# Cross-attention and feed-forward layer on one core: variance of x1 by sums and squares, paired exponentials, eight x buffers, and another order on every engine

### What does this kernel compute?

```python
x = x + xattn(layernorm(x), ctx, ctx, mask, ...)   # one head of width 16, softmax over 64 keys, tiled 16 times, times Wo
x = x + ffn(layernorm(x), w1, b1, w2, b2)          # 256 -> 1024 -> 256, exact GELU

def layernorm(x):  m = mean(x); v = var(x); return (x - m) / sqrt(v + 1e-5)
def xattn(q, ctx): scores = qh @ kh.T / 4; scores[mask] = -1e9; return tile(softmax(scores) @ vh) @ Wo
def ffn(x):        h = gelu(x @ binarize(w1).T + b1); return h @ binarize(w2).T + b2
def binarize(w):   return mean(abs(w), axis=1) * sign(w)
```

### What was edited?

Six things change. The mean and variance of x1 no longer come from bn_stats: `residual` on DVE also leaves the sum of each row of x1, `means` scales it by -1/256, ACT squares x1 less its mean and leaves the sum of the squares (`squares`), and `norm(b, 1)` on POOL scales that sum; its own `nmean` operation is gone. The exponentials of two batches are made one behind the other, with four buffers for scores and exponentials in place of two. x has eight buffers in place of six. The loads of the setup are in another order (Wk and Wq first, the context later). Two norms of x more stand ahead of the loop (of batches 4 and 5). The pieces in every engine's list and step are in another order.

```diff
-    NX = 6
+    NX = 8
+    NE = 4
 # def norm(b, n), POOL
-                pool.wait_ge(stats[n], val(b, 1, 1))
-                nc.gpsimd.tensor_scalar(vare[n][:, :], st[n][b % 2][:, :, 1], 1.0, EPS, ALU.mult, ALU.add) \
-                    .then_inc(norm_steps[n], 1)
-                nc.gpsimd.tensor_scalar(nmean[n][:, :], st[n][b % 2][:, :, 0], -1.0, 1.0, ALU.mult,
-                                        ALU.mult).then_inc(norm_steps[n], 1)
+                if n == 0:
...
+                else:
+                    pool.wait_ge(mean_ready, val(b, 1, 1))
+                    pool.wait_ge(squared, val(b, 1, 1))
+                    nc.gpsimd.tensor_scalar(vare[1][:, :], x1_square[b % 2][:, :], 1.0 / D, EPS, ALU.mult,
+                                            ALU.add).then_inc(norm_steps[1], 1)
+                    less_mean = x1_nmean[b % 2]
 # POOL, setup and step
             norm(3, 0)
+            norm(4, 0)
             shift(1)
+            norm(5, 0)
             shift(2)
             def step(b):
+                add_b2(b - 1)
                 norm(b, 1)
+                shift(b + 3)
+                norm(b + 6, 0)
                 add_residual(b - 2)
-                norm(b + 4, 0)
-                add_b2(b)
-                shift(b + 3)
 # def exp(b), ACT
+                if absent(b) or b > 1 and b % 2 == 0:
+                    return
+                for g in ((b,) if b < 2 else (b - 1, b)):
...
+                    nc.scalar.activation(e_sb[g % NE][:, :, :], sc[g % NE][:, :, :], ACT.Exp).then_inc(exped, 1)
 # ACT, new
+            def squares(b):
+                act.wait_ge(mean_ready, val(b, 1, 1))
+                for j in range(T):
+                    last = nc.scalar.activation(magnitudes[:, j * D:(j + 1) * D], x1[b % 2][:, j, :], ACT.Square,
+                                                bias=x1_nmean[b % 2][:, j:j + 1], scale=1.0,
+                                                accum_out=x1_square[b % 2][:, j:j + 1])
+                last.then_inc(squared, 1)
 # ACT, step
             def step(b):
-                round_h(b - 1, 0)
-                gelu(b - 1, 2)
-                gelu(b - 1, 3)
-                round_h(b - 1, 1)
-                exp(b + 2)
-                round_x(b, 1)
-                gelu(b - 1, 4)
                 gelu(b - 1, 5)
-                round_e(b + 2)
                 round_h(b - 1, 2)
                 gelu(b - 1, 6)
                 gelu(b - 1, 7)
                 round_h(b - 1, 3)
+                round_e(b + 2)
+                squares(b + 1)
+                round_x(b + 6, 0)
                 gelu(b, 0)
-                round_x(b + 4, 0)
                 gelu(b, 1)
+                round_h(b, 0)
+                gelu(b, 2)
+                gelu(b, 3)
+                round_h(b, 1)
+                round_x(b + 1, 1)
+                exp(b + 4)
+                gelu(b, 4)
 # DVE, new, and residual
+            def means(b):
+                dve.wait_ge(x1_ready, val(b, 2, 2))
+                wait(dve, normed[1], val(b - 2, 1, 1))
+                nc.vector.tensor_scalar(x1_nmean[b % 2][:, :], x1_sum[b % 2][:, :], -1.0 / D, None,
+                                        ALU.mult).then_inc(mean_ready, 1)
-                        scalar=einv[m][:, j:j + 1], in1=x_in[b % NX][:, j, :], op0=ALU.mult, op1=ALU.add)
+                        scalar=einv[m][:, j:j + 1], in1=x_in[b % NX][:, j, :], op0=ALU.mult, op1=ALU.add,
+                        accum_out=x1_sum[m][:, j:j + 1])
 # DVE, step
             def step(b):
-                row_max(b + 3)
-                split_x(b + 4, 0)
-                statistics(b + 1, 1)
+                lo(b - 1, 2)
+                split_x(b + 5, 0)
+                lo(b - 1, 3)
+                split_e(b + 2)
+                raw_statistics(b + 7)
+                scores(b + 4)
+                statistics(b + 7)
+                mask_scores(b + 4)
                 invert_sums(b + 2)
+                row_max(b + 4)
                 lo(b, 0)
                 residual(b + 2, 0)
-                scale_z(b - 1)
-                raw_statistics(b + 5, 0)
-                statistics(b + 5, 0)
                 lo(b, 1)
                 split_x(b + 1, 1)
+                scale_z(b - 1)
                 residual(b + 2, 1)
-                scores(b + 4)
-                lo(b, 2)
-                split_e(b + 3)
-                mask_scores(b + 4)
-                lo(b, 3)
-                raw_statistics(b + 2, 1)
+                means(b + 2)
                 sum_e(b + 3)
 # PE, step
             def step(b):
+                second_product(b - 1, 0)
+                second_product(b - 1, 1)
                 first_product(b, 0)
                 first_product(b, 1)
-                second_product(b - 1, 2)
+                score(b + 4)
                 first_product(b, 2)
                 first_product(b, 3)
+                second_product(b - 1, 2)
                 attend(b + 2, 0)
                 second_product(b - 1, 3)
                 first_product(b, 4)
                 first_product(b, 5)
                 attend(b + 2, 1)
-                second_product(b, 0)
-                score(b + 4)
                 first_product(b, 6)
                 first_product(b, 7)
-                second_product(b, 1)
 # SP, step
             def step(b):
-                load_x(b + 5)
-                turn_hi(b, 1)
-                turn_lo(b, 1)
-                turn_e(b + 2)
-                turn_hi(b + 4, 0)
+                load_x(b + 8)
+                turn_hi(b + 1, 1)
+                turn_lo(b + 1, 1)
+                turn_lo(b + 5, 0)
                 store(b - 2)
-                turn_lo(b + 4, 0)
+                turn_e(b + 3)
+                turn_hi(b + 7, 0)
```

More of the change, by code:

```diff
@@ L59, in xattn_ffn_kernel @@
         wk_sb, wq_sb, wkT, wqT = (wkq[:, n, :, :] for n in range(4))
-        wv_sb = sb("wv_sb", [P, KD, D])
+        wvv = sb("wvv", [P, 2, KD, D])
+        wv_sb, wvT = (wvv[:, n, :, :] for n in range(2))
         wo_sb = sb("wo_sb", [P, KD, D])
-        wvT = sb("wvT", [P, KD, D])
         qh_sb = sb("qh_sb", [P, KD, HD])
@@ L124, in xattn_ffn_kernel @@
             + [ctx_sb[:, n * T:(n + 1) * T, :] for n in range(2)] \
[L125 to L128, removed]
+            + [wkq[:, 2 * n:2 * n + 2, :, :].rearrange("p w k d -> p (w k) d") for n in range(2)] \
+            + [wvv[:, :, :, :].rearrange("p w k d -> p (w k) d")] \
+            + [vh_tile[:, 0:B // 2, :, :].rearrange("p b h t -> p (b h t)").rearrange("p (j d) -> p j d", j=T)]
+        st_raw = [sb(f"st_raw{n}", [P, T, 6]) for n in range(2)]
+        st = [sb(f"st{n}", [P, T, 2]) for n in range(2)]
+        x1_sum = [sb(f"x1_sum{n}", [P, T]) for n in range(2)]
+        x1_nmean = [sb(f"x1_nmean{n}", [P, T]) for n in range(2)]
+        x1_square = [sb(f"x1_square{n}", [P, T]) for n in range(2)]
+        nmean = sb("nmean", [P, T])
         vare = [sb(f"vare{n}", [P, T]) for n in range(2)]
@@ L137, in xattn_ffn_kernel @@
         xT_lo = [[sb(f"xT_lo{n}{m}", [P, T, KD, P], F16) for m in range(2)] for n in range(2)]
-        sc = [sb(f"sc{n}", [P, T, SK]) for n in range(2)]
+        sc = [sb(f"sc{n}", [P, T, SK]) for n in range(NE)]
         nmax = [sb(f"nmax{n}", [P, T]) for n in range(2)]
-        e_sb = [sb(f"e_sb{n}", [P, T, SK]) for n in range(2)]
+        e_sb = [sb(f"e_sb{n}", [P, T, SK]) for n in range(NE)]
         e_hl = [sb(f"e_hl{n}", [P, T, 2, SK], F16) for n in range(2)]
@@ L222, in xattn_ffn_kernel @@
         out_stored = [sem(f"out_stored{n}") for n in range(2)]
-        raw_stats = [sem(f"raw_stats{n}") for n in range(2)]
-        stats = [sem(f"stats{n}") for n in range(2)]
+        raw_stats = sem("raw_stats")
+        stats = sem("stats")
+        mean_ready = sem("mean_ready")
+        squared = sem("squared")
         norm_steps = [sem(f"norm_steps{n}") for n in range(2)]
@@ L302, in load_x @@
                     sp.wait_ge(pe_kq_heads, 1)
+                elif b == 6:
+                    sp.wait_ge(pe_v_head, 1)
+                elif b == 7:
+                    sp.wait_ge(pe_V, B // 2)
                 wait(sp, x1_ready, val(b - NX, 2, 2))
@@ L373, in load_mask @@
                   .then_inc(loaded["mask"], 16)
-            load_ctx()
-            load_x(0)
             load_w(wk_sb, Wk, "wk")
             load_w(wq_sb, Wq, "wq")
+            load_x(0)
+            load_ctx()
+            load_b1()
+            load_x(1)
+            load_mask()
             load_w(wv_sb[:, :, :], Wv, "wv")
-            load_x(1)
-            load_b1()
             load_w(wo_sb[:, :, :], Wo, "wo")
@@ L385, in _ @@
             load_x(3)
+            load_x(4)
             load_w(w2_sb[:, :, :], w2, "w2")
+            load_x(5)
             turn_hi(1, 0)
-            load_x(4)
-            load_mask()
             turn_lo(1, 0)
-            turn_sign_1(0)
             turn_hi(2, 0)
             turn_lo(2, 0)
+            load_x(6)
+            turn_lo(3, 0)
+            turn_sign_2(0)
```

(175 more changed lines are left out.)

64 lines of the change are left out of this document (26 added, 38 removed).

### What does the profiler show before the change?

The page is one execution under the profiler, slowest core; times in us unless marked ns, Lnnn a source line. Parts: engine busy times, 40 slices in busy tenths (PEclk is TensorE's granted clock), DMA queues, the critical chain, the costliest instruction groups (busy, mean ns, idle before and its releaser), DMA issues.

```text
span 329.9 us, 6163 instructions
## 1 busy us (share of the span) xinstructions
PE 297.6 (90%) x2055; PEld 201.5 (61%) x2055; DVE 285.9 (87%) x637; ACT 261.3 (79%) x330; POOL 247.9 (75%) x412
## 2 busy tenths in 40 slices
PE   1999999598989898989899989898989899999994
PEld 1735666265657575757576657575666666676673
DVE  0999996999999999999998999999999796976444
ACT  1079553799898989898989798989899989788770
POOL 2480608695999999999999999999999857668331
PEclk9995755999999999999999999999999999999998
DMA  7957668283547493839474747473535425251311
GB/s 238 329 203 156 75 104 112 63 171 64 127 66 201 69 194 69 195 74 193 80 193 80 193 80 194 80 192 71 138 66 143 67 79 67 78 130 30 100 64 64
DMA packets 85183, 40.33 MB, mean 122 GB/s; under 512 B 77464, under 2 KB 80672, under 8 KB 85152
## 3 DMA queue, kind: packets, MB, share of 16 engines
q1 hardware_dynamic: 84240, 39.90, 53.6%
q10 hardware_dynamic: 912, 0.05, 0.2%
HBM read 12.80 MB, written 8.39 MB: 64 GB/s over the span
## 4 chain that ended last, share of the span: by engine, by line
PE 40%; POOL 28%; DVE 13%; DMA 8%; issue 6%; ACT 5%; SPq 0%; POOLq 0%; DVEq 0%; ACTq 0%
PE psY L1336 17%; PE psZ L1351 16%; POOL xh L458 8%; DMA xT_lo<-w_sb 6%; POOL x1b L482 4%; POOL w_sb L493 4%; POOL rstd L447 4%; POOL sc L469 3%; PE psY L1239 3%; DVE st_raw L717 3%; PE psW L1312 2%; DMA x_in<-in_x 2%; POOL vare L442 2%; PE psW L1292 2%; ACT psY L579 1%
## 5 line engine op out<-in xcount | busy, mean ns | idle before, releaser
L1351 PE MATMUL psZ<-sgn2T,h_hi 128*128 128x256 f16 x512 | 115.2, 273 | 0.0
L1351 PE MATMUL psZ<-sgn2T,h_lo 128*128 128x256 f16 x512 | 115.2, 273 | 0.0
L1336 PE MATMUL psY<-xT_hi,sgn1T 128*128 128x512 f16 x256 | 97.0, 379 | 15.3 <-DMA xT_lo<-w_sb 12.2
L579 ACT ACTIVATE psY<-psY,b_col,alpha1x 128x512 f32<-128x512 f32 x128 | 93.5, 750 | 12.4 <-PE psY L1336 9.6
L839 DVE SCALAR_TENSOR_TENSOR h_lo<-psY,h_scale,h_hi 128x1024 f16<-128x1024 f32 x64 | 81.2, 1269 | 18.8 <-ACT h_hi L588 18.8
L1336 PE MATMUL psY<-xT_lo,sgn1T 128*128 128x512 f16 x256 | 97.0, 379 | 0.0
L588 ACT ACTIVATE h_hi<-psY,h_scale 128x1024 f16<-128x1024 f32 x64 | 71.2, 1113 | 4.5
L493 POOL TENSOR_TENSOR w_sb<-w_sb,x1b 128x256 f32<-128x256 f32 x62 | 47.1, 791 | 14.3 <-DVE w_sb L853 14.3
L1351 PEld LDWEIGHTS psZ<-sgn2T,h_hi 128*128 128x128 f16 x512 | 50.1, 98 | 9.7 <-DVE h_lo L839 0.2
L1351 PEld LDWEIGHTS psZ<-sgn2T,h_lo 128*128 128x128 f16 x512 | 50.1, 98 | 9.5
L1336 PEld LDWEIGHTS psY<-xT_hi,sgn1T 128*128 128x128 f16 x256 | 25.0, 98 | 43.1 <-issue 16.1
(11 more groups left out here) (145 smaller groups left out, 449.3 us busy)
## 6 DMA issues: line engine op xcount, KB each, us to landing
out_x<-w_sb SPq DMA_DIRECT2D x15, 512.0 KB, 3.1
x_in<-in_x SPq DMA_DIRECT2D x6, 512.0 KB, 4.2
ctx_sb<-in_x SPq DMA_DIRECT2D x6, 512.0 KB, 4.2
w_sb<-in_L_ffn_w SPq DMA_DIRECT2D x2, 1024.0 KB, 8.2
wkq<-in_x SPq DMA_DIRECT2D x4, 512.0 KB, 4.1
ctx_sb<-in_ctx SPq DMA_DIRECT2D x1, 1024.0 KB, 6.0
out_x<-w_sb SPq DMA_DIRECT2D x2, 256.0 KB, 2.1
wkq<-in_L_xattn_Wk SPq DMA_DIRECT2D x1, 256.0 KB, 7.2
```

What stands on the lines that cost most here:

```text
L579: nc.scalar.activation(y, y, ACT.Gelu, bias=b1_col[:, c:c + 1], scale=alpha1x[:, c:c + 1]).then_inc(gelu_done, 1)
L1336: last = nc.tensor.matmul(psY[q % 2][:, c % 2, :], sgn1T[:, c, k, :], part[b % 2][:, :, k, :], start=(n == 0), stop=(n == 2 * KD - 1))
L1351: last = nc.tensor.matmul(Z[n][:, (j % 2) * D:(j % 2 + 1) * D].rearrange("p (k t) -> p k t", k=KD), part[q][:, u, j * P:(j + 1) * P], sgn2 ...
```

### How long did it take before?

| What | Before |
|---|---|
| PE, DVE, ACT, POOL busy, us of 329.9 | 297.6, 285.9, 261.3, 247.9 |
| mean granted clock of PE, share of full speed | 0.95 (0.55 to 0.69 from 20 to 60 us, else near 1) |
| table loads on ACT | 28, of 1283 ns each |
| bn_stats (L717), 128 x 256 | 411 ns, four per batch and norm |
| idle time of PE before L1336, ended by the transposing DMA of `xT_lo` of x1 | 12.2 us in 11 waits |
| PE busy, 60 to 280 us | 202.5 of 220 us |
| PE, first and second product alone, per batch (290.43 to 304.32 us, in the chain of waits) | 13.89 us |

### Faster or slower?

Change in run time: -1.3%.

The changed kernel takes 329.01 us (median of 6 runs, 327.88 to 330.26) against 333.54 us before; the ratio is 0.9873, 95% interval [0.9836, 0.9911]: faster by 1.3%, about 4.2 us. The profiled execution took 327.90 us, with a span of 326.1 us.

A forecast was written before the change was run, and what follows sets the result against it. POOL was taken to bound the loop. 0.5 us less per batch over some 13 batches (6.5 us) plus perhaps 3 us from two norms moved into the setup gave 333.3 - 9.5 = 324 us, between 314 and 335.

The forecast's parts named there:

- POOL as the limit: Mid-run loop: POOL bounds the kernel, 56.29 of 60 us busy, 16.91 us per batch from shift to shift.
- the batch: Loop: about 16.4 us per batch expected after the change, 0.5 us less than before.
- the `nmean` that goes: POOL's batch: one operation with the gap behind it is taken out, 0.28 us.
- The setup I leave as it is: Setup: no change counted, since PE is nearly always busy there at a low clock.
- the new hop from DVE over ACT to POOL: Norm of x1: the hop delays it, part of the strongest way to slower, about 336 us; chance of slower 0.16.
- The two norms give perhaps 3 us more: Two norms moved from loop to setup let POOL start some 9 us of work ahead; perhaps 3 us gained.
- The 0.5 us per batch: Loop: 0.5 us less per batch over some 13 batches, 6.5 us in all.
- DVE's relief: DVE's batch in the loop: loses about 1.4 us of bn_stats.
- ACT's sum: ACT's batch: saves 1.28 us of table loads, gains about 1.8 us of squares, 15.2 + 0.5 = 15.7 us.
- ACT as the bottleneck: Loop: squares cost 0.6 us rather than 0.4, 17.1 us per batch, about 336 us; chance of slower 0.16.

### Why was the prediction right or wrong?

The forecast was 324 us, 9.5 us less than before; measured were 329.0 us, 4.2 us less by the ratio. The direction was right, the time lay in the range, and the size was less than half.

**Main cause of the outcome.** The kernel is faster because of the new order of the engines' lists, with what came with it (two norms run ahead, eight x buffers, four buffers for scores and exponentials, another order of the loads), and not because of the two new methods. With the variance put back on DVE and the exponentials single again, all the rest (called the order alone below) measured 0.9871 of the time before [0.9841, 0.9902]; the whole change measured 0.9873. In the loop POOL goes from operation to operation with only short handover gaps; in the new order its batch takes 16.43 us (16.46 in the mean of six batches) rather than 16.91 with the old methods, and 16.35 with the new ones, until PE becomes the limit around batch 10. That the gain is 4.2 us and not more comes in part from the start: in the profile the changed kernel reaches the first product of batch 1 at 82.8 us, 6.4 us later than before, and gains 10.1 us from there to batch 15.

**Right: POOL as the limit, and, partly by luck, the batch.** The prediction read POOL as what bounds the loop and expected about 16.4 us per batch, 0.5 less; measured are 16.35. It derived 0.28 us of the 0.5 from the `nmean` that goes. For the rest it named only the shift, which the new order may shorten, and gave no size. The runs put the weight the other way: with the order alone, and `nmean` still in the kernel, the batch is 16.46 us, so that the new methods bring only another 0.1. Four operations change their length most by their place in POOL's list. Before, shift 1.52, first `vare` of the norm of x 1.05, addition of b2 2.77 and of the residual 2.78, 8.12 us in all; with the order alone 0.61, 0.20, 3.94 and 2.78, 7.53 us. That is 0.6 us less, where the batch fell by 0.48. Two more vary: in the norm of x `xh` takes 2.17 us rather than 2.58, and `nmr` 0.23 to 1.21 rather than 0.20.

**Wrong: no term for the start ("The setup I leave as it is").** This is the step that failed: the sum had nothing for what comes ahead of the steady loop, and the profile of the changed kernel has 6.4 us there, 2.6 in the setup and 3.8 in batch 0.

The setup's lists are reordered too, and the first product of batch 0 starts at 61.8 us rather than 59.2 in the profile, and between 60.6 and 65.2 us in the profiles of the six kernels that share the new loads and, but for single pieces, the new lists. Two parts can be read. From the first attention output of batch 0 to the first product it takes 19.6 us rather than 17.5: the sums for alpha2, which before stood ahead of it, and the transposes of the bounds now lie in this stretch, where PE is nearly always busy at the half clock (granted 0.50 from 30 to 60 us; before 0.55 to 0.63). The rest varies from run to run: the first transposes of x on PE start at 19.4 to 24.5 us in these profiles, before at 20.2. The context, which is now loaded behind Wk, Wq and x, explains only about 1 us of that spread (its first transposes start at 9.8 to 11.0 us); in the two latest profiles the same matmuls also took longer (the eight of the context with the weights 5.1 and 5.3 us rather than 3.6). These parts are read from traces and were not tested by a run of their own. That a late setup is hardly made good later shows in two kernels that differ only in DVE's first step: batch 0 starts at 60.6 and 64.5 us in their profiles, batch 15 at 301.4 and 304.7.

Batch 0 takes 21.0 us, not 17.2, because in step 0 ACT's list has the squares of batch 1 ahead of the first GELU of batch 0, and that GELU starts 7.8 us later than before. The prediction named the new hop from DVE over ACT to POOL as a way to slower, for the norm of x1; that the squares, while they wait, also hold up ACT's own list in the first batch, it left out. With that GELU moved ahead of the squares, batch 0 took 17.1 us and the time was 0.9779 of before. Even then 2.6 of the 3.9 us were given back, since behind it, by the traces, POOL's list sets the pace and not the first GELU: the late batch 0 really costs 1.3 us by these starts, and 3.1 us by the two ratios. With the setup's 2.6 us that is 3.9 us or more of the 5.3 us by which the gain fell short of the forecast.

**About right, as far as the traces show: "The two norms give perhaps 3 us more".** POOL could not use the lead at once: between 60 and 102 us it waited 6.6 us (2.30, 3.77 and 0.56) for the squares, about as long as it had waited before for row maxima (2.81 and 3.51). The lead shows at the end. POOL runs out of norms of x two batches earlier, and from batch 10 to 12 a batch takes 15.66 us, with PE busy for 31.94 of the 32 us from 229 us on, rather than 16.91. From batch 10 to 15 the changed kernel gains 3.4 us. No run undoes the lead alone, so how much of this is the lead's is not shown. The 0.5 us per batch, on the other hand, held for nine batches and not for 13: with the GELU moved, so that no late start is made good, the gain from batch 1 to 10 is 4.2 us where the sum had 6.5.

**Right, but for nothing: DVE's relief.** The prediction took 1.4 us of bn_stats off DVE's batch. DVE got 3.1 us per 60 us less busy, which is that 1.4 us, but it wasn't the limit, and with the variance put back on DVE the ratio is 0.9830 [0.9768, 0.9891], if anything lower.

**ACT's sum was about right, and it was near the edge.** The forecast had ACT at 15.7 us per batch with the squares and half the table loads; measured are 57.11 of 60 us, 15.6. A square with its accumulator read costs 0.49 us, between the 0.40 of the forecast (which added one read for all four) and the 0.6 of its rival. That rival, ACT as the bottleneck at 17.1 us per batch, was near: with the squares and single exponentials a batch took 17.37 us and the kernel 343.0 us, 2.6% slower than before. The pairing does not make the kernel faster; it pays for the squares. With bn_stats on DVE the pairing changes the ratio only from 0.9871 to 0.9830, and their intervals overlap. The Trainium skill, page "ScalarE: Activation LUTs", section "What ACT_TABLE_LOAD costs", puts a switch at 1283 ns plus a drain of about 1380 ns. The 1283 ns are here too; the drain is not: in the kernel with single exponentials an exponential starts 1.29 us after the start of its table load, and the load back follows 0.44 us later, behind the 0.42 us of the exponential, so a switch costs 1.3 us here.

**Open.** Which of the other lists POOL's order needs, and how much of the gain is the lead of the norms, the buffers of x and of the scores, or the order of the loads, was not taken apart. POOL's new order alone, in the old kernel, took 454.1 us: the shift waited 161.5 us for the row maxima. So the gain does not come from POOL's list by itself.

### What carries over to other kernels?

Where several in-order engines are nearly full, undo the parts of a change one by one and then all at once: here two methods that shift work cancelled each other, and only the order of the lists, with what came with it, was left. Give the start of a pipeline a term of its own in the sum: here the loop gained 10.1 us behind batch 1, and 6.4 were lost ahead of it. A step that is right for the steady loop can be wrong for its first pass, when something that hangs on the next batch stands ahead of the first one; look at the first batch by itself, and at what the wait there really delays. And the order of one engine's list is not a change by itself: POOL's new order gained nothing without lists on the other engines that produce its inputs in that order, and made the old kernel 36% slower.

### What did the runs show of the hardware?

The time of an operation on POOL in the trace depends on its place in the list. The shift takes 1.52 us behind the four additions of b2, even where POOL had then stood idle for 2.81 us (at 64.01 us before), and about 0.61 us behind the normalisation; with nothing but POOL's list moved it was 624 ns. The 128 x 4 `vare` takes 1.05 us right behind the four additions of the residual and 0.20 us behind those of b2. Of two groups of four additions back to back one takes about 1 us longer, but not always the same one: residual and b2 took 2.78 and 3.94 us in the new order with the old methods, and 3.75 and 2.77 us with only POOL's list moved. So they pay the extra time once rather than twice; what causes it, the traces do not tell.

An ACT square with a bias per partition and a row sum takes 496 ns and follows the one before at 0.49 us, where the absolute value with a row sum followed at 0.40 us. Squares stand between GELUs without a table load. On DVE the row sum of x1 adds a record of 0.08 us for reading the accumulator, four times a batch, but the next operation starts with it: from two residuals to the next operation it takes 0.81 us rather than 0.79.

PE's clock fell once more behind the setup, after a stretch of little work. From 60 to 69 us PE was busy for 5.58 of 9 us, between 69 and 72 us for 0.61 of 3 us; between 72 and 75 us the granted clock was 0.50, the lower of its two levels (1.2 GHz), and it was back at 1.00 (2.4 GHz) from 78 us on. In that time a matmul of 512 columns started every 0.43 us rather than every 0.22.
